# Attention and router bodies in another order on four engines, the slot placement one body later

## The diff under test

On TensorE the product of the pair before now stands directly behind the first scores, the four hidden chunks in one row behind it, and the prefix product behind them, for every body. The transpose of the router's input and the second product stand ahead of the logits, and the return of the logits stands two hidden chunks later. VectorE computes the shares one body later and ahead of the slots, and chooses and marks at the end of the body. ScalarE puts the fourth relu of a pair behind the next body's first decay, and the exponential of the shares one body later. GpSimd sends the slots one body later, and there is one more body.

```diff
-LAG = 4
+LAG = 5
@@ TensorE, body(j)
                 if j and has(j):
                     scores(j, 0)
-                hidden(j - 3, 4)
-                if has(j - 4) and j <= PAIRS:
-                    prefix(j - 4)
-                hidden(j - 3, 5)
                 if has(j - 1):
                     pv(j - 1, 1)
-                hidden(j - 3, 6, 7)
+                hidden(j - 3, 4, 5, 6, 7)
+                if has(j - 4):
+                    prefix(j - 4)
                 if j == 2:
                     busy_array(12)
                 if has(j):
                     scores(j, 1)
+                if has(j - 2):
+                    router_T(j - 2)
+                if has(j):
+                    pv(j, 0)
                 if has(j - 3):
                     router_logits(j - 3)
-                if has(j - 2):
-                    router_T(j - 2)
-                if has(j - 3):
-                    logits_back(j - 3)
-                if has(j):
-                    pv(j, 0)
...
-                hidden(j - 2, 0, 1, 2)
-                if has(j - 3) and j >= PAIRS:
-                    prefix(j - 3)
-                hidden(j - 2, 3)
+                hidden(j - 2, 0, 1)
+                if has(j - 3):
+                    logits_back(j - 3)
+                hidden(j - 2, 2, 3)
@@ VectorE, body(j)
                 if has(j - 1):
+                    denominators(j - 1)
                     square_sums(j - 1)
-                    denominators(j - 1)
                     head_var(j - 1)
                 if has(j - 4):
-                    place(j - 4)
+                    shares(j - 4)
                 if has(j - 1):
                     weigh_heads(j - 1)
                 if has(j - 2):
                     rest_of_xfT(j - 2)
-                if has(j - 3):
-                    choose(j - 3)
+                if has(j - 4):
+                    place(j - 4)
                 if has(j):
                     weigh(j, 1)
...
                 if has(j - 1):
                     scale_heads(j - 1)
-                if has(j - 3):
-                    mark(j - 3)
-                if has(j - 1):
                     residual(j - 1)
                     res_var(j - 1)
+                if has(j - 3):
+                    choose(j - 3)
+                    mark(j - 3)
                 if j == PAIRS + 1:
                     rest_of_w1(0, 0)
-                if has(j - 3):
-                    shares(j - 3)
@@ ScalarE, body(j)
-                relus(j - 3, 4, 5)
+                relus(j - 3, 3)
+                if has(j - 1):
+                    copy_o(j - 1, 1)
+                relus(j - 3, 4)
                 if has(j - 1):
                     square_o(j - 1, 1)
-                    copy_o(j - 1, 1)
-                relus(j - 3, 6, 7)
-                if has(j - 3):
-                    copy_lgT(j - 3)
+                relus(j - 3, 5, 6)
+                if has(j - 4):
+                    gate_exp(j - 4)
+                relus(j - 3, 7)
                 if has(j - 2):
                     copy_xfT(j - 2)
                 if j and has(j):
                     decay(j, 1)
-                relus(j - 2, 0)
                 if has(j - 3):
-                    gate_exp(j - 3)
-                relus(j - 2, 1)
+                    copy_lgT(j - 3)
+                relus(j - 2, 0, 1)
                 if has(j):
+                    square_o(j, 0)
                     copy_o(j, 0)
-                    square_o(j, 0)
-                relus(j - 2, 2, 3)
+                relus(j - 2, 2)
@@ GpSimd, body(j)
-                if has(j - 4):
-                    send_slots(j - 4)
+                if has(j - 5):
+                    send_slots(j - 5)
```

## The program it belongs to

```python
x = x + tanh(g_xattn[0]) * _L0_xattn_ref(_layernorm(x), ctx, ctx, ...)   # 8 heads, decay matrix D, causal
x = x + tanh(g_ffn[0]) * _L0_ffn_ref(_layernorm(x), ...)

# _L0_xattn_ref, its core
C = qk * D
normalizer = maximum(abs(sum(C)), exp(-max_log_D))
h = einsum('bhst,bhtd->bhsd', C / (normalizer + 1e-6), vh)
h_norm = (h - mean) / sqrt(var + 1e-5) * norm_w

# _L0_ffn_ref, its core (N = 2048 tokens, H = 1024, E = 8, K = 2, CAP = 1024)
logits = relu(x @ rw1 + rb1) @ rw2 + rb2          # the router
vals, ids = top_k(logits, K);  probs = softmax(vals)
pos = cumsum(one_hot(ids_f, E), axis=0) - 1       # the slot of each choice within its expert
disp = zeros((E, CAP, C)).at[ids_f, pos_c].add(xr * keep)
h = relu(einsum('enc,ech->enh', disp, ew1) + eb1)
eo = einsum('enh,ehc->enc', h, ew2) + eb2
y = eo[ids_f, pos_c] * (probs_f * keep)
```

## Where the time went without the edit

| | before |
|---|---|
| median of 3 runs, us | 478.44 |
| the profiled execution's own time, us | 479.79 |
| its span, us | 478.0 |
| mean granted TensorE clock | 0.958 |
| PE busy, us (share) | 428.3 (90%) |
| DVE busy, us (share) | 291.9 (61%) |
| ACT busy, us (share) | 251.2 (53%) |
| POOL busy, us (share) | 220.7 (46%) |

### Profiler output for the unedited kernel

The page is one execution under the profiler, slowest core; times in us unless marked ns, Lnnn a source line. Parts: engine busy times, 40 slices in busy tenths (PEclk is TensorE's granted clock), DMA queues, the critical chain, the costliest instruction groups (busy, mean ns, idle before and its releaser), DMA issues.

```text
span 478.0 us, 12373 instructions
## 1 busy us (share of the span) xinstructions
PE 428.3 (90%) x3218; PEld 376.5 (79%) x3219; DVE 291.9 (61%) x672; ACT 251.2 (53%) x501; POOL 220.7 (46%) x257
## 2 busy tenths in 40 slices
PE   2998999989998757599989999999899999999970
PEld 2687978879887623499988999999799999999970
DVE  1935567887888656285596544857855445554440
ACT  2557667767865550265574446648453444444430
POOL 1302355576866355315533654256744455443231
PEclk9989699998999979799999999999999999999996
DMA  8902233863216632545348332343222232222221
GB/s 240 275 1 95 89 130 107 294 96 122 94 47 220 137 87 51 198 162 131 59 121 275 52 58 44 99 124 52 44 38 40 44 44 33 38 40 33 25 25 11
DMA packets 44370, 46.33 MB, mean 97 GB/s; under 512 B 16704, under 2 KB 38848, under 8 KB 44208
## 3 DMA queue, kind: packets, MB, share of 16 engines
q1 hardware_dynamic: 35824, 35.66, 25.7%
q0 software_dynamic: 8512, 10.26, 13.1%
HBM read 36.24 MB, written 9.73 MB: 96 GB/s over the span
## 4 chain that ended last, share of the span: by engine, by line
PE 78%; DVE 5%; DMA 5%; ACT 4%; issue 3%; SPq 1%; another core or an unknown queue 1%; POOL 1%; DVEq 0%; POOLq 0%; ACTq 0%
PE ps L837 22%; PE ps L817 21%; PE ps L660 10%; PE ps L826 7%; PE ps L636 6%; PE ps L621 2%; PE ps L806 2%; PE ps L611 2%; PE ps L671 2%; DMA pairs<-xf_tab,meta_g 1%; DMA pairs<-in_x_dram 1%; DMA meta_s<-meta_tab 1%; DVE stats L887 1%; ACT d_sb L1241 1%; PE ps L648 1%
## 5 line engine op out<-in xcount | busy, mean ns | idle before, releaser
L438 POOL TENSOR_TENSOR spare<-half 128x1 f32<-128x1 f32 x100 | 35.6, 356 | 148.5 <-ACT pairs L1379 56.4
L837 PE MATMUL ps<-w2h,hTh 128*128 x312 | 90.2, 289 | 3.4 <-DVE hTl L1178 3.3
L837 PE MATMUL ps<-w2h,hTl 128*128 x312 | 87.0, 279 | 0.0
L837 PE MATMUL ps<-w2l,hTh 128*128 x312 | 86.9, 279 | 0.0
L1475 POOL DMA_INDIRECT out_dram<-pairs,meta_s x39 | 64.4, 1650 | 23.1 <-POOL spare L438 17.5
L1379 ACT ACTIVATE pairs<-pairs,meta_s 128x256 f32<-128x256 f32 x39 | 19.9, 509 | 87.1 <-DVE pairs L1184 82.7
L837 PEld LDWEIGHTS ps<-w2h,hTh 128*128 128x128 f32 x312 | 58.6, 188 | 4.3 <-issue 4.3
L1169 DVE TENSOR_TENSOR pairs<-ps,b 128x512 f32<-128x512 f32 x78 | 50.2, 685 | 17.3 <-PE ps L826 17.3
L837 PEld LDWEIGHTS ps<-w2l,hTh 128*128 128x128 f32 x312 | 58.7, 188 | 0.0
L1374 ACT ACTIVATE hTh<-pairs 128x512 fp32r<-128x512 f32 x78 | 47.9, 632 | 20.2 <-DVE pairs L1169 20.1
L837 PEld LDWEIGHTS ps<-w2h,hTl 128*128 128x128 f32 x312 | 58.5, 188 | 0.0
(11 more groups left out here) (174 smaller groups left out, 850.3 us busy)
## 6 DMA issues: line engine op xcount, KB each, us to landing
pairs<-in_L_ffn_ew_dram SPq DMA_DIRECT2D x16, 1024.0 KB, 6.1
m_bc<-m_dram SPq DMA_DIRECT2D x14, 512.0 KB
pairs<-in_ctx_dram SPq DMA_DIRECT2D x8, 256.0 KB, 6.1
pairs<-in_x_dram SPq DMA_DIRECT2D x8, 256.0 KB, 6.3
out_dram<-xr SPq DMA_DIRECT2D x8, 256.0 KB, 3.5
xf_tab<-xf SPq DMA_DIRECT2D x8, 256.0 KB, 4.3
hbuf<-in_L_ffn_rw_dram SPq DMA_DIRECT2D x1, 1024.0 KB
pairs<-in_L_ffn_eb_dram SPq DMA_DIRECT2D x1, 1024.0 KB, 6.4
```

The costliest lines, as they stand in the source:

```text
L438: step.inc(pool.tensor_tensor(spare[:], half[:, 0:1], half[:, 0:1], ALU.add))
L837: ins = pe.matmul(YP, t[:, m, :], w[:, bass.ds(place_of(code), 1), m, :].rearrange("p a n -> p (a n)"), start=first, stop=last)
```

## Expected

The prediction took TensorE to bound the full bodies, so the change could only close gaps. Its terms, -1 -1 +0.7 and 0.2 for small gaps, made about -1.5 us: 476.9 us, range 474.0 to 480.2.

## Measured

Slower: a run takes 0.8% more time than it did.

The kernel got slower: 482.47 us, the median of 42 runs (476.58 to 490.23), against 478.10 us for the kernel before, the median of 42 runs beside them (473.03 to 482.86). The ratio is 1.008, 95% interval 1.0058 to 1.0101. The ratios and their intervals leave out each kernel's slower executions, so they can differ a little from the quotient of the medians, which is 1.009 here. Single executions of either kernel spread over 2%, more than the change is worth, so medians decide and a trace is read by its stretches. The traced execution after took 484.37 us, its span 482.6; two more traces of the same kernel, of 479.89 and 484.64 us, stand under the experiments.

What follows compares the result with a forecast made beforehand.

Steps and rivals of the forecast that it cites:

- In full bodies TensorE is the limit: Full bodies: TensorE busy 14.89 of 14.90 us; the change removes no TensorE work, so it can only close the few gaps.
- the wait of 1.68 us ahead of the logits' return: Full bodies' one large gap, with ScalarE late; two hidden chunks and the logits now hide part of it, worth 1 us.
- VectorE's 12.73 of 14.90 us: VectorE's busy time in the full bodies, beside TensorE's 14.89 of 14.90 us.
- the first two terms: Gains of 1 us from the late-ScalarE gap in full bodies and 1 us in all from bodies 8 and 9.
- Bodies 8 and 9: Logits (1.07 us) run under the router input's copy, their return (0.61 us) moves out: about 0.5 us gained in each.
- The end of the drain gives back 0.7 us: Drain: last slots ready 2.4 to 2.6 us later; GpSimd had 1.85 us idle, so last send starts about 0.7 us later.
- the sum: The prediction's total: -1 -1 +0.7 and 0.2 for small gaps, about -1.5 us, giving 476.9 us.
- The expert tiles keep their length: Expert tiles, after the drain: they wait for the last send and keep their length.
- The strongest way to a slower end: VectorE chooses and marks last, meets next weighing late: 0.6 us in each of five bodies, no hidden delay, 480.5 us.

## Afterwards

### Why the prediction was wrong

The main cause of the slower kernel: the sends of the slots leave GpSimd one body later, but they still leave from two buffers. VectorE has to wait until the sends of a pair are done before it writes the slots of the pair two after, in body 6 and again before the last slots, 3.63 and 3.17 us in the trace. With a third buffer, placed so that no other tile moved, the changed kernel took 479.44 us where the whole change took 483.84 on the same chip. Against the kernel before on that chip the ratios are 1.0023 (0.9988 to 1.0057) and 1.0101 (1.0026 to 1.0176), 3.7 us apart, about as much as the change had lost (1.008, 3.8 us). The other direction agrees: with nothing changed but the sends, and the one more body that they need, the kernel before had a ratio of 1.0097 (1.0058 to 1.0136), and with the third buffer as well, on another chip, 1.0032 (0.9992 to 1.0072). On the other chip the comparison does not show in the times: the whole change had 1.0020 (0.9979 to 1.0062) there, and with a third buffer that also moved other tiles by 48 bytes 1.0048, of which the slower expert tiles are 1.8 us. In its trace the waits were gone, and the bodies and the drain together were 4.1 us shorter.

By stretches, in the mean of three traces of the whole change and two of the kernel before: the seven bodies between the first and the eighth transpose of the router's input took 93.5 and 93.9 us, the drain from there to the first expert tile 37.4 and 34.3. So the drain shows the loss. In the bodies the wait took back what the new order gained.

Point by point:

- *In full bodies TensorE is the limit, and the change can only close gaps.* Right in part: an undisturbed body took 13.2 instead of 13.47 us, a gain that the prediction did not have, and the wait of 1.68 us ahead of the logits' return did not come back. But the prediction took VectorE's 12.73 of 14.90 us as slack. With TensorE faster, VectorE stood at 14.15 of 15 us in the kernel with three buffers, and TensorE waited for it 0.7 to 0.9 us at a time. And gaps of other kinds came in: the seven bodies together fell by 0.4 us in the mean, not by the 2 us of the first two terms.
- *Bodies 8 and 9, which have no head product to cover the router's input, gain 0.5 us each.* Right in the first trace, where the stretches from the sixth transpose of the router to the eighth shrank from 12.81 and 11.81 us to 12.34 and 10.93, 1.35 us in all.
- *The end of the drain gives back 0.7 us.* This is the step that failed. The prediction held that the last send starts 0.7 us later, as the prefix comes later and GpSimd had 1.85 us to spare. It followed the late sends only to the place where they start on GpSimd, and did not ask who waits for the sends to be done. From the eighth transpose of the router's input to the first expert tile three traces of the whole change took 37.79, 36.29 and 37.98 us and two of the kernel before 34.62 and 34.00: 3.0 us more in the mean, not 0.7. With three buffers the stretch took 34.94 and 34.10. Without the wait the prediction's working comes out: with three buffers and no other tile moved, TensorE's count of the slots stood 16.37 us behind the eighth transpose where it stands 15.65 before the change, 0.7 us later; with two buffers it stood 18.3 to 19.8 us behind it.
- *The same omission left out the wait in body 6*, which was in no term of the sum. The body with it took 18.96 us in the first trace, 5.7 us more than the body before it; 2.58 us of that is TensorE idle, and the rest is about what 8.6 us at a mean granted clock of 0.60 give away (3.4 us, an estimate). It is not a fixed price: in the other two traces of the whole change VectorE waited 3.28 and 1.34 us there, TensorE idled 2.17 and 0.57, and the longest full body took 16.85 and 15.44 us.
- *The expert tiles keep their length.* Right in the first pair of traces, 283.8 and 284.0 us from the first expert tile to the end; open beyond it. The other two traces of the whole change took 286.3 and 286.1 us there, the other one of the kernel before 283.3. Some 1.5 us of this stands at the very end: a gap of 2.57 us ahead of the last tile's second product stands in all ten traces, and behind it TensorE kept the full clock in four (the kernel before in both) and fell towards the lower level in six, among them two of the three of the whole change. The two kernels with the old order and late sends are among the six as well.
- *The strongest way to a slower end is VectorE, which meets the weighing late: 480.5 us.* In body 6 the place was right, since it is the weighing on VectorE that TensorE waited for, but most of the lateness came from a wait inside VectorE's slot computation and not from its order. The order seems to cost something too: with the waits gone it was no faster than the old (1.0023, 0.9988 to 1.0057), although its undisturbed bodies are 0.27 us shorter.

Why the sends are done so late stays open; no run moved a transfer. In the drain, the last send of pair 5 was issued at 170.23 us, 1.1 us behind a weight load of 1 MB. No packet of the sends moved between 169 and 175 us, while 208 of the load's did, and the slots could be written at 179.36. But no queue moved a packet from 170.5 to 172 us, and in body 6 the last packet of the sends had moved by 122 us, 4 us ahead of the release. So the load is at most a part of it. The kernel before had such a stretch too, no packet of a send between 168 and 172.5 us beside a weight load and 128 in the 2.5 us behind it, and there nobody waited. The Trainium skill, page "DMA: Bandwidth & Descriptors", section "Anatomy of one DMA — SWDGE (gpsimd) path", puts the fixed part of a DMA at about 2 us. By that page's figure the send would have been done near 173 us, an estimate; the trace, with its release 9.1 us after the issue, does not bear that out here.

Open too is the size of the loss: the whole change measured 1.008, 1.002 and 1.010. The clock behind the last gap, told above, is 1.5 us of what differs from one execution to another.

### What to carry to other kernels

When an instruction that starts a transfer is moved later, look for every wait that the end of the transfer releases, and count the buffers: here one body of delay with two buffers left one body less for the transfer, and a third buffer, 48 bytes for each partition, took away a loss of about 4 us. The duration of the issuing row is no measure of when the transfer is done. And when one engine is made to run ahead, add up the next busiest engine over the new, shorter period before calling its idle time slack.

### What the runs showed of the hardware

A small indirect store can be done long after it is issued. In the drain it took 9.1 us from issue to release beside a load of 1 MB, with no packet of any send moved from 169 to 175 us; in body 6 it took 11.0 us, 4 us of them behind its last packet. The median from issue to landing is 1.7 us in the same trace.

Where a tile lies changed the time of TensorE's weight loads, by one trace of the shifted layout: with the hidden rows of the experts 48 bytes further on, the mean load of layer 2 took 191 to 192 instead of 188 ns and the mean matmul 283 instead of 279, and 39 tiles took 1.8 us longer. With the 48 bytes given back the tiles took 256.92 us again (256.81 in the whole change, 258.59 with the shift).

The same gap in TensorE's work need not have the same effect on its clock. In the first trace after the change the 8.6 us behind a gap of 2.58 us had a mean granted clock of 0.60. Behind the gap of 2.57 us ahead of the last tile's second product, the next 3 us had a clock of 1.00 in four traces and of 0.50 to 0.76 in six. And in the changed kernel with three buffers gaps of only 0.67 and 0.88 us were followed by 4 us at 0.50.
